# The head of a gated depthwise kernel: image 0 in three transfers, cell sums and zero products on TensorE, another split of tile 0

### What is the reference?

```python
# layer 0, a gate per channel
g = relu(bn2(einsum('nchw,oc->nohw', x, wg1))).mean((2, 3))   # only image 0 is needed
xg0 = (relu(tanh(g @ wg2.T + bg2)) + beta)[0]                 # 32 shares
# round(xg0 / xg0.sum() * 96) gives channel borders; filt[c] is one of 32 7x7 bases
xp = x.reshape(n, c, 7, 8, 7, 8).mean((3, 5))                 # 7x7 cells of 8x8
y = relu(bn1((xp * filt).sum((2, 3)) @ w1d[:, :, 1].T + b1d))
x = x * y + x
# layer 1, a 3x3 depthwise convolution whose weights come from the image's means
t = relu(bn(x.mean((2, 3)) @ w1.T))
wt = (t @ w2.T + b2) * mask    # taps left-up, up, right-up, left stay
out = depthwise_conv(x, wt) + bias
```

### What does the change do?

Image 0 comes in three transfers of 128 partitions (one per input slice t) instead of four of 32 partitions, and each slice is multiplied as it lands; the gate weights are built by VectorE from a broadcast load and a mask that is loaded apart from the other wide constants, ahead of image 0. The small parameters (early, narrow) go through ScalarE's DMA queue. TensorE sums the first 2 of 7 rows of cells of tiles 0, 1 and 2 over their 8 lines by products with the identity (8 matmuls of 112 columns each), and VectorE reduces the 112 columns; GpSimd folds rows 4 to 6 of tile 1 and none of tile 2 (before: rows 0 to 3 of tile 1 and 0 to 2 of tile 2). Products with zeros stand ahead of TensorE's waits in the head. Tile 0 is split 20/18/18 (before 27/18/11), the last tile 22/17/10/7 (before 25/16/10/5). The diagonals are signalled one by one.

```diff
+FIRST_ROWS = (20, 18, 18, 0)
 ROWS = (27, 18, 11, 0)
 TAIL_ROWS = (24, 16, 9, 7)
-LAST_ROWS = (25, 16, 10, 5)
+LAST_ROWS = (22, 17, 10, 7)
...
-HEAD_FOLDED = (0, 4, 3)
+
+ARRAY_CELLS = ((0, 2), (0, 2), (0, 2))
+FOLDED_1 = (4, 7)
+ARRAY_AT = (BANK_D * BANK, (BANK_D + 1) * BANK, (BANK_D + 2) * BANK)
...
-    x_image0 = x[0, :, :, :].rearrange("c h w -> c (h w)").rearrange("(q t) (j f) -> j q t f", t=PER, j=GROUP)
+    x_image0 = x[0, :, :, :].rearrange("c h w -> c (h w)").rearrange("(q t) (j f) -> t q j f", t=PER, j=GROUP)
...
         def _(sp):
-            sp.dma_start(early_sb[:, :], early[:, E_GATE2:E_END]).then_inc(early_in, 16)
-            sp.dma_start(gate_one[:, :, :], early.rearrange("(q t) e -> q t e", t=PER)).then_inc(gate_one_in, 16)
-            for j in range(GROUP):
-                sp.dma_start(image0[QUAD * j:QUAD * (j + 1), :, :], x_image0[j]).then_inc(image0_in[j], 16)
-            sp.dma_start(narrow_sb[:, :], narrow).then_inc(narrow_in, 16)
+            sp.dma_start(gate_one[:, :], early.rearrange("(q j t) e -> q j (t e)", j=1, t=PER).broadcast_to(
+                [QUAD, GROUP, PER * E_END])).then_inc(gate_one_in, 16)
+            sp.dma_start(wide_sb[:, 0:W_BIAS], wide[:, 0:W_BIAS]).then_inc(ident_in, 16)
+            for t in range(PER):
+                sp.dma_start(image0[:, t, :], x_image0[t]).then_inc(image0_in[t], 16)
...
+            dve.wait_ge(gate_one_in, 16)
+            dve.wait_ge(ident_in, 16)
+            for t in range(PER):
+                vec.tensor_tensor(gate_w[:, t, :].rearrange("p (j o) -> p j o", j=GROUP),
+                                  gate_one[:, E_END * t:E_END * t + NF].rearrange("p (j o) -> p j o", j=1).broadcast_to(
+                                      [P, GROUP, NF]),
+                                  quarter_of.rearrange("p (j o) -> p j o", o=1).broadcast_to([P, GROUP, NF]),
+                                  ALU.mult).then_inc(gate_placed, 1)
...
+            def sum_array(j):
+
+                first, end = ARRAY_CELLS[j]
+                dve.wait_ge(array_cells, j + 1)
+                return vec.tensor_reduce(stats[:, 0, j % PER, first * DCT:end * DCT],
+                                         array_cells_of(j).rearrange("p (c d) -> p c d", d=BLK),
+                                         AX.X, ALU.add)
...
-            sum_direct(0, 5, DCT).then_inc(cells_done, 1)
+            dve.wait_ge(loaded[0], 16)
+            sum_direct(0, 2, 3)
...
-            dve.wait_ge(loaded[1], 16)
-            sum_direct(1, HEAD_FOLDED[1], DCT)
+            sum_direct(0, 3, 5)
             dve.wait_ge(later_mm, 1)
...
-            sum_once_folded(1, 1, HEAD_FOLDED[1]).then_inc(cells_done, 1)
+            sum_direct(0, 5, DCT)
+            sum_array(0).then_inc(cells_done, 1)
+            dve.wait_ge(loaded[1], 16)
+            sum_direct(1, 2, FOLDED_1[0])
+            sum_once_folded(1, 1, *FOLDED_1)
+            sum_array(1).then_inc(cells_done, 1)
             dve.wait_ge(part_in, 16)
-            sum_direct(2, HEAD_FOLDED[2], HEAD_PART)
+            sum_direct(2, 2, HEAD_PART)
             dve.wait_ge(loaded[2], 16)
             sum_direct(2, HEAD_PART, DCT)
-            sum_once_folded(2, 2, HEAD_FOLDED[2]).then_inc(cells_done, 1)
+            sum_array(2).then_inc(cells_done, 1)
...
             sca = nc.scalar
+            sca.dma_start(early_sb[:, :], early[:, E_GATE2:E_END]).then_inc(early_in, 16)
+            sca.dma_start(narrow_sb[:, :], narrow).then_inc(narrow_in, 16)
...
             def seed_b(k):
-                if k > 0:
+                if k == 0:
+                    act.wait_ge(warmed, 1)
+                else:
                     act.wait_ge(b_out, k)
...
+            def sum_cells(j, begin, stop):
+
+                first, end = ARRAY_CELLS[j]
+                cells = xin[:, j % IN_BUFS, PAD:].rearrange("p (a b f) -> p a b f", a=DCT, b=BLK)
+                for b in range(begin, stop):
+                    ins = mm(array_cells_of(j), ident, cells[:, first:end, b, :],
+                             start=(b == 0), stop=(b == BLK - 1))
+                if stop == BLK:
+                    ins.then_inc(array_cells, 1)
+
             pe.wait_ge(zeroed, 1)
-            for b in range(BANK_B, BANK_D):
-                mm(banks[:, b, :], zeros[:, 0:P], zeros[:, :], start=True, stop=True)
-            warm(1)
-            pe.wait_ge(gate_placed, GROUP)
-
-            for j in range(GROUP):
-                pe.wait_ge(image0_in[j], 16)
+            def prime(bank):
+
+                for b in range(bank, bank + 2):
+                    mm(banks[:, b, :], zeros[:, 0:P], zeros[:, :], start=True, stop=True)
+
+            def keep_warm(products, columns=BANK):
+
+                for _ in range(products):
+                    ins = mm(banks[:, BANK_B + 1, 0:columns], zeros[:, 0:P], zeros[:, 0:columns], start=True, stop=True)
+                return ins
+
+            prime(BANK_B)
+            warm(2)
+            pe.wait_ge(gate_placed, PER)
+
             for t in range(PER):
+                if t == PER - 1:
+                    warm(2)
+                pe.wait_ge(image0_in[t], 16)
                 for half in range(2):
                     part = slice(GATE_HALF * half, GATE_HALF * (half + 1))
                     ins = mm(gate_out[:, part], gate_w[:, t, :], image0[:, t, part], start=(t == 0), stop=(t == PER - 1))
             ins.then_inc(gate_mm, 1)
+            warm(3)
             pe.wait_ge(gate_relu, 1)
             mm(p_gate2, w_gate2, gate_sum[:, :], start=True, stop=True).then_inc(gate2_mm, 1)
+            warm(1)
             pe.wait_ge(narrow_in, 16)
             pe.wait_ge(xg_done, 1)
             mm(p_s, ones, xg[:, :], start=True, stop=True).then_inc(s_mm, 1)
+            warm(1)
             pe.wait_ge(counted, 1)
...
             ins.then_inc(bounds_mm, 1)
+            pe.wait_ge(loaded[0], 16)
+            sum_cells(0, 0, 3)
             pe.wait_ge(hit_done, 1)
             mm(p_later, tri, hit[:, :], start=True, stop=True).then_inc(later_mm, 1)
+            sum_cells(0, 3, BLK)
             pe.wait_ge(rows_chosen, 1)
...
-            warm(2)
+            pe.wait_ge(loaded[1], 16)
+            sum_cells(1, 0, BLK)
+            pe.wait_ge(part_in, 16)
+            sum_cells(2, 0, BLK)
+            prime(BANK_A)
+            keep_warm(1)
             pe.wait_ge(wide_in, 16)
             mix(0)
+            keep_warm(1)
             hide(0)
+            keep_warm(1, BANK // 2)
             make_taps(0)
+            keep_warm(1, BANK // 4)
             spread_taps(0)
+            keep_warm(2).then_inc(warmed, 1)
```

More of the change, by code:

```diff
@@ L65 @@
 N_END = N_TAP + TAPS * C
-W_BIAS = 0
+W_QUARTER = 0
+W_IDENT = W_QUARTER + GROUP
+W_BIAS = W_IDENT + P
 W_MIX = W_BIAS + PER
 W_HIDE = W_MIX + PER * C
-W_IDENT = W_HIDE + HID
-W_IMAGE = W_IDENT + P
+W_IMAGE = W_HIDE + HID
 W_PICK = W_IMAGE + GROUP
@@ L97, in split @@
 def split(k):
+    if k == 0:
+        return FIRST_ROWS
     if not tail(k):
@@ L140, in build @@
         rows8 = sb("rows8", [P, 2, DCT * W])
-        gate_one = sb("gate_one", [QUAD, PER, E_END])
+        gate_one = sb("gate_one", [P, PER * E_END])
         gate_w = sb("gate_w", [P, PER, P])
@@ L192, in build @@
         w_mix = wide_sb[:, W_MIX:W_HIDE].rearrange("p (t c) -> p t c", t=PER)
-        w_hid = wide_sb[0:C, W_HIDE:W_IDENT]
-        ident = wide_sb[:, W_IDENT:W_IMAGE]
+        w_hid = wide_sb[0:C, W_HIDE:W_IMAGE]
+        quarter_of = wide_sb[:, W_QUARTER:W_IDENT]
+        ident = wide_sb[:, W_IDENT:W_BIAS]
         image_of = wide_sb[:, W_IMAGE:W_PICK]
@@ L217, in build, with array_cells_of @@
         gate_out = banks[:, BANK_A:BANK_B, :].rearrange("p b f -> p (b f)")[:, BANK - GATE_HALF:BANK + GATE_HALF]
+        def array_cells_of(j):
+            first, end = ARRAY_CELLS[j]
+            return banks[:, :, :].rearrange("p b f -> p (b f)")[:, ARRAY_AT[j]:ARRAY_AT[j] + (end - first) * W]
         small = banks[:, BANK_S, :]
@@ L271, in build @@
         wide_in = sem("wide_in")
-        image0_in = [sem(f"image0_in_{j}") for j in range(GROUP)]
+        image0_in = [sem(f"image0_in_{t}") for t in range(PER)]
+        ident_in = sem("ident_in")
+        array_cells = sem("array_cells")
+        warmed = sem("warmed")
         part_in = sem("part_in")
@@ L276, in build @@
         zeroed = sem("zeroed")
-        gate_zeroed = sem("gate_zeroed")
         gate_placed = sem("gate_placed")
@@ L358, in _ @@
             load(2, HEAD_PART * BLK, H).then_inc(loaded[2], 16)
-            sp.dma_start(wide_sb[:, :], wide).then_inc(wide_in, 16)
+            sp.dma_start(wide_sb[:, W_BIAS:W_END], wide[:, W_BIAS:W_END]).then_inc(wide_in, 16)
             for k in range(PER, IN_BUFS):
@@ L390, in _ @@
             eng = nc.gpsimd
-            eng.memset(gate_w[:, :, :], 0.0).then_inc(gate_zeroed, 1)
             eng.memset(expo[:, :], -0.5).then_inc(expo_set, 1)
@@ L397, in _, with fold_once @@
```

(60 more changed lines are left out.)

### What does the profiler show before the change?

The page is one execution under the profiler, slowest core; times in us unless marked ns, Lnnn a source line. Parts: engine busy times, 40 slices in busy tenths (PEclk is TensorE's granted clock), DMA queues, the critical chain, the costliest instruction groups (busy, mean ns, idle before and its releaser), DMA issues.

```text
span 218.5 us, 2505 instructions
## 1 busy us (share of the span) xinstructions
PE 196.0 (90%) x742; PEld 120.5 (55%) x742; DVE 193.4 (89%) x223; ACT 134.8 (62%) x208; POOL 172.6 (79%) x169
## 2 busy tenths in 40 slices
PE   7382875999999999999999999999999999899990
PEld 3041464675666566657655764675556656665550
DVE  6137958999999999999999999999999997989992
ACT  2001115367585768576867687577658796989960
POOL 4005149799999999999999999999999996696870
PEclk9888555899999999999999999999999999999999
DMA  4999999939999999999999999999999475446677
GB/s 104 262 429 402 441 427 432 417 111 344 425 413 395 413 418 420 427 423 423 430 425 423 439 425 425 430 434 417 432 432 386 188 298 220 184 184 294 294 293 296
DMA packets 8157, 79.07 MB, mean 362 GB/s; under 512 B 1040, under 2 KB 1072, under 8 KB 2128
## 3 DMA queue, kind: packets, MB, share of 16 engines
q1 hardware_dynamic: 8144, 78.92, 88.3%
HBM read 40.38 MB, written 38.54 MB: 361 GB/s over the span
## 4 chain that ended last, share of the span: by engine, by line
PE 47%; DVE 34%; ACT 7%; issue 5%; DMA 3%; SPq 1%; DVEq 1%; ACTq 0%
PE banks L857 33%; DVE banks L643 17%; DVE xout L643 7%; ACT banks L722 4%; DVE xout L652 3%; DMA xout<-x 3%; PE banks L805 3%; PE banks L842 2%; PE banks L828 2%; PE banks L849 2%; PE banks L830 2%; PE banks L792 1%; DVE stats L533 1%; DVE sums L552 1%; DVE stats L520 1%
## 5 line engine op out<-in xcount | busy, mean ns | idle before, releaser
L857 PE MATMUL banks<-xin,diag 128*128 128x330 f32 (+4 forms) x480 | 158.7, 483 | 2.8 <-ACT banks L722 2.7
L857 PEld LDWEIGHTS banks<-xin,diag 128*128 128x128 f32 x480 | 89.2, 193 | 54.8 <-issue 36.3
L722 ACT ACTIVATE banks<-xin,wide_sb,coef 128x616 f32<-128x616 f32 (+4 forms) x77 | 84.8, 1119 | 17.0 <-DVE xout L652 10.2
L402 POOL TENSOR_TENSOR halves<-xin 128x1568 f32<-128x1568 f32 (+2 forms) x22 | 74.0, 3368 | 22.9 <-DVE count L592 13.6
L643 DVE SCALAR_TENSOR_TENSOR banks<-xin,coef,banks 128x1485 f32<-128x1485 f32 (+2 forms) x48 | 82.9, 1727 | 1.6 <-ACT banks L722 0.4
L643 DVE SCALAR_TENSOR_TENSOR xout<-xin,coef,banks 128x1485 f32<-128x1485 f32 (+4 forms) x31 | 42.1, 1377 | 0.9 <-issue 0.3
L407 POOL TENSOR_TENSOR halves<-halves 128x784 f32<-128x784 f32 x18 | 33.3, 1849 | 1.4
L652 DVE SCALAR_TENSOR_TENSOR xout<-xin,coef,banks 128x990 f32<-128x990 f32 (+1 forms) x24 | 29.1, 1212 | 1.7 <-PE banks L857 1.6
L717 ACT ACTIVATE diag<-wide_sb,coef 128x128 f32<-128x128 f32 x72 | 23.4, 389 | 10.5 <-DVE coef L579 10.5
L761 ACT ACTIVATE xout<-banks 128x616 f32<-128x616 f32 (+2 forms) x24 | 15.8, 656 | 15.4 <-PE banks L857 14.8
L412 POOL TENSOR_TENSOR rows<-halves 128x392 f32<-128x392 f32 x18 | 18.3, 1017 | 1.4
(11 more groups left out here) (79 smaller groups left out, 115.1 us busy)
## 6 DMA issues: line engine op xcount, KB each, us to landing
xin<-x SPq DMA_DIRECT2D x23, 1568.0 KB, 10.4
out<-xout SPq DMA_DIRECT2D x23, 1568.0 KB, 12.6
xout<-x SPq DMA_DIRECT2D x4, 294.0 KB, 5.2
xin<-x SPq DMA_DIRECT2D x1, 1120.0 KB, 14.7
out<-xout SPq DMA_DIRECT2D x1, 700.0 KB, 3.3
wide_sb<-wide SPq DMA_DIRECT2D x1, 499.5 KB, 16.0
xin<-x SPq DMA_DIRECT2D x1, 448.0 KB, 15.3
out<-xout SPq DMA_DIRECT2D x1, 448.0 KB, 3.4
```

The costliest lines, as they stand in the source:

```text
L402: eng.tensor_tensor(halves[:, j % 2, 0:end, :], cells[:, :, 0, :], cells[:, :, 1, :], ALU.add).then_inc(once_folded, 1)
L722: return sca.activation(acc, above_rows(k, first, end), ACT.Identity, bias=bias[:, k % PER:k % PER + 1], scale=weight(k, UP))
L857: return mm(to, diag[:, k % 2, which, :], grid(k)[:, irows, cols], start=False, stop=(which == LEFT), skip_group_check=True)
```

### What were the times without the change?

| what | value |
|---|---|
| time, median of 3 (lowest to highest) | 220.35 us (218.67 to 220.83) |
| time of the profiled execution | 220.57 us |
| its span | 218.5 us |
| busy share of the span: PE, DVE, ACT, POOL | 90%, 89%, 62%, 79% |
| DMA over the span | 362 GB/s |

### Faster or slower?

Change in run time: -1.2%.

The changed kernel takes 217.65 us (217.23 to 218.5, 12 runs) against 220.84 us (218.67 to 222.69, 12 runs) for the kernel before: a ratio of 0.9883, 95% interval 0.986 to 0.9906. It is faster by 1.2%, or 3.2 us by the medians, and its runs lie closer together. Ratios leave out runs over 1.5% above the fastest of their kernel. The forecast was 215.2 us. The profiled execution took 218.06 us, with a span of 216.3 us against 218.5 us before.

A forecast was written before the change was run, and what follows sets the result against it. One chain from image 0's landing to the coefficients was taken to bound the head and tile 0; 3 us at the seed, 1.8 us on tile 0 and 0.4 us at the last tile sum to 5.2 us: 215.2 us, likeliest 212.3 to 218.2.

The forecast's parts named there:

- The head: Stretch before the first taps: VectorE's first seed starts near 31.5 instead of 34.39 us, a gain of 3 us.
- the start of the mix: In the stretch before the first taps: mix starts near 26.3 instead of 27.19 us.
- The part of 2 us for the stretch from mix to seed at full clock: Before tile 0: mix to first seed takes about 5.2 instead of 7.2 us if bank fills hold the clock.
- The gate product: Before the first taps: with three wide transfers, two thirds overlap the loading; it ends near 10 instead of 15.8 us.
- The 32 cell-sum records: TensorE's cell sums of tiles 1 and 2, before the mix: 0.15 to 0.2 us each, 5 to 6 us together.
- The term that failed: 1.8 us for tile 0: Tile 0: VectorE's rows fall from 27 to 20, saving 1.8 us of the 12.6 us to tile 1.
- The term of the wrong sign: 0.4 us for the last tile: Last tile: three rows fewer on VectorE save about 0.4 us.
- The way to lose that the prediction named: Head: clock stays at half, 32 records cost 0.4 us each, mix near 36 us, kernel 227 us; slower 0.06.

### Why was the prediction right in its direction and wrong in its size?

**The main cause of the gain is TensorE's clock, which the products with zeros hold.** In the kernel before, the granted clock was 0.50 (1.2 GHz) from 24 to 34 us; TensorE had been busy for 2.45 of the 8 us ahead of that. In the changed kernel it was busy for 7.79 of these 8 us, and the clock is 1.00 (2.4 GHz). With the zeros alone added to the kernel before, it took 217.13 us (four runs), a ratio of 0.9845 (0.9788 to 0.9902); with all of the change except the zeros, 222.68 us, a ratio of 1.0031 (0.9978 to 1.0085). So the gain comes with the zeros, and the rest has none of its own. The Trainium skill's page "TensorE: Matmul & The Clock Gate" says in its section "What's actually happening" that "the default state is throttled, and activity releases the throttle"; the traces agree: the granted clock of that stretch was 0.50, and with products of zeros in the waits 1.00.

**The head: right on the clock, and near on the start of the mix by luck.** The mix is the first small product of the chain that makes the taps' coefficients; the first seed is VectorE's first operation on tile 0. The prediction let the mix start at 26.3 us and the first seed at 31.5 us, a gain of 3 us. It was 26.61 and 31.96 us, a gain of 2.43 us. The part of 2 us for the stretch from mix to seed at full clock (7.2 to 5.2 us) came as 7.20 to 5.35 us.

That the mix came so near to 26.3 us is luck. Two sizes were off and made up for each other. The gate product was to end near 10 us and ended at 12.63 us: TensorE's own zeros stood ahead of the third slice (9.84 to 11.32 us) for 1.5 us, and earlier zeros ran from 5.03 to 7.37 us, where the product's first records followed. Without any of these zeros it still ended only at 12.08 us, since its twelve records then took 6.26 us. The 32 cell-sum records were to take 5 to 6 us and took 3.8 us. And the prediction added up TensorE's work to the start of the mix, while VectorE's ended last: TensorE's bank fills were done at 25.89 us, VectorE's last sum at 26.46 us.

**Why an earlier gate moved the mix so little.** The count is VectorE's last step ahead of the channel borders; it follows from the gate. VectorE's instructions ran in the order of its program. Before, 2.6 us of tile 0's cell sums (2.02 and 0.60 us) ran ahead of the count, in the wait for the gate. The changed program puts all cell sums behind the count. From the count to the release of the mix it took 8.26 us before (18.79 to 27.05 us) and 10.09 us after (16.37 to 26.46 us); of the 2.4 us that the count gained 0.6 were left. TensorE's cell sums took little off VectorE, since GpSimd also folds less: VectorE's own reduces for tiles 0 to 2 add up to 7.9 us in the trace, 9.2 us before, and VectorE now waits 0.56 us for TensorE's sums of tile 1. That the mix hangs on the count was shown by loading image 0 in four transfers again in the changed kernel: count and mix both came 2.0 us later, and it took 220.11 us, a ratio to the kernel before of 1.0005 (0.9975 to 1.0036), zeros and all. So the early image is worth 2 us in the changed order, and the changed order had cost nearly as much: with the zeros alone, with the old loads and the old order, the mix starts at 25.79 us, 0.8 us before that of the changed kernel.

**The term that failed: 1.8 us for tile 0.** The prediction took VectorE's 20 instead of 27 rows as time on the path. VectorE did reach tile 1 sooner: 11.45 us from first seed to first tap of tile 1 (31.96 to 43.41 us), not 12.64. But TensorE got the seven rows, and its 26 records of tile 0 filled 10.20 us without a gap; with the old split put back into the changed kernel they took 8.28 us. TensorE reached the middle of tile 1 at 44.68 against 47.43 us, a gain of 2.75 us, of which the first seed had given 2.43. Even the 0.3 us left are not the rows': from the first seed to that point it is 13.04 us before and 12.72 us after, but 12.66 us with the old split put back, and 12.66 us again with the zeros alone, where the split is the old one too. The kernel before has the old split as well, but its 26 records took 10.29 us, at a granted clock of 0.60 from 34 to 42 us. So the held clock gave the 0.3 us, and of the 1.8 us nothing came: what VectorE saved, TensorE's longer work took up.

What the new split does instead is keep TensorE fed. With 27/18/11 put back into the changed kernel the median was 219.87 us (eight of twelve runs above 219.3 us), while none of the changed kernel's twelve runs took more than 218.5 us. In the profile of that kernel TensorE waited 1.96 us at the end of tile 0, the granted clock from 42 to 47 us was 0.81, and ten records took 4.98 instead of 3.30 us. Its four runs in which the mean clock stayed at 0.994 or more took 217.03 to 217.43 us, so where the clock holds, the split is worth nothing. The zeros alone, with the old split, had a wait of 1.40 us there and went on at a clock of 1.00 in the profiled run; why one wait brings the clock down and another doesn't was not settled.

**The term of the wrong sign: 0.4 us for the last tile.** VectorE's three rows fewer were to end the kernel sooner. They did end VectorE sooner, by 0.47 us counted from tile 0's first tap on TensorE (177.61 against 178.08 us with the old split put back). But the stores stand in one queue, behind the one that needs GpSimd's rows, and GpSimd now has seven rows instead of five. In the changed kernel GpSimd ends at 210.44 and VectorE at 211.29 us, so that nearly the whole tile is stored at the end, 5.0 us to the end of the span. With the old split they end at 209.17 and 211.30 us, and it is 3.8 us. The median fell from 217.65 to 217.06 us. The two spans differ by 1.2 us, of which 0.46 us were there already when tile 0's taps began; the new split's cost is the other 0.7 us or so. This account is read from the traces; the intervals of the two medians' ratios to the kernel before overlap.

**The way to lose that the prediction named** was a clock that stays at half, 227 us. Without the zeros that mechanism came, at a smaller price: the kernel took 222.68 us, and the 32 cell-sum records 5.41 us in all instead of 0.4 us each.

The sum, by the two profiled executions: 2.4 us at the first seed, 0.3 us in tile 0, half a microsecond lost between there and the end, 2.2 us of span in place of 5.2 us. By the medians the gain is 3.2 us; the profiled execution of the changed kernel was 0.4 us above its median, that of the kernel before 0.3 us below.

### What carries over to other kernels?

Where TensorE has few and short matmuls with waits between them, look at the granted clock of the stretch first: a handful of products with zeros may be worth more than a new order of loads and sums, and they can be tried alone. A gain on one link of a chain can be lost when the engine behind it gets its other work moved behind that link (here 1.8 of 2.4 us), so measure from link to link (here from count to mix) and not only when the first link ends. Rows taken from one engine are worth time only up to the next engine's limit. At the end of a kernel, look at the order of the stores, too, before an engine's last rows are moved to another.

### What did the runs show of the hardware beyond that?

A short wait of TensorE can be followed by a loss that is larger than what the wait itself moved. With the old split of tile 0 put back, TensorE waited 1.96 us at the end of tile 0, and the mix behind the wait came only 0.25 us later than in the changed kernel (43.97 against 43.72 us); the next ten records then took 1.7 us longer, and the medians are 2.2 us apart. It isn't the same in every execution: that kernel ran in 217.0 to 221.6 us, in step with its mean granted clock (0.995 to 0.981).

In the first 10 us the profile's granted clock is 1.00 in the kernel after, yet the products with zeros there ran at half pace: four records of 512 columns took 3.78 us at the start and 1.90 us later (23.99 us). In the first microseconds of this trace the duration of a record tells the pace, and the clock column doesn't. The Trainium skill's page "TensorE: Matmul & The Clock Gate" warns in its section "Seeing it yourself" that the profiler's clock events were seen to be unreliable; the trace here agrees for the start (3.78 against 1.90 us at the same granted clock).
